# Attention heads: row-wise inverse sums by DMA through HBM, and products in the shared bank issued before the mixing

### What does this kernel compute?

```python
def gat_layer(x, graph, W, b):
    h = x @ W
    s = jnp.einsum('bnd,bmd->bnm', h, h) * graph
    s = jnp.where(s == 0.0, NEG_INF, s)
    a = jax.nn.softmax(s, axis=2)
    return jnp.einsum('bnm,bmd->bnd', a, h) + b
heads = jax.vmap(lambda W, b: gat_layer(flow_x, graph, W, b))(Wh, bh)
...
x = jax.nn.leaky_relu(cat, negative_slope=0.01)
out = gat_layer(x, graph, W_out, b_out)
```

### Which lines change?

The spread product, the diagonal and the copy `o_raw` are dropped. Instead SyncE issues two DMAs for each half: the four columns of inverse sums go to a line of 512 floats in HBM, and that line comes back broadcast to all 128 partitions (`rinv_rows`). VectorE multiplies it with `o_ps` directly, and that frees `o_ps`; this is placed at steps 3 and 7 of VectorE's loop, where it was at 4 and 8. `head_out` (steps 1 and 5) and the products for U (steps 2 and 3) are issued behind the scores, ahead of the mixing. The second bias moves on ScalarE from step 6 to 7, the copy of the values from 1 to 2, and `w_now` and `o_norm` get two slots.

```diff
-                USES = 7
-                SPREAD, CAT = (0, 4), (1, 5)
-                U, PROJ = (2, 3), 6
+                USES = 5
+                CAT, U, PROJ = (0, 3), (1, 2), 4
...
-                def spread(pe, p, at, half):
-
-                    pe.wait_ge(diag_ok, 2 * p + half + 1)
-                    pe.wait_ge(misc_used, at + SPREAD[half] + 1)
-                    for k in range(2):
-                        ins = nc.tensor.matmul(misc[:], ones_r[:], diag[:, k].rearrange("p j n -> p (j n)"),
-                                               start=(k == 0), stop=(k == 1))
-                    ins.then_inc(misc_ok, 1)
...
+                def head_out(pe, slot, p, at, half):
                     pe.wait_ge(w_ok, p + 1)
+                    pe.wait_ge(att.av_used, 2 * p + half + 1)
                     pe.wait_ge(misc_used, at + CAT[half] + 1)
...
+                def spread(sp, slot, half, inverted, used, count):
+
+                    wait_apart(sp, att.rinv_ok, inverted)
+                    wait_apart(sp, att.av_used, used)
+                    sp.dma_start(rinv_line[half].rearrange("(j n) -> n j", j=4),
+                                 att.rinv[:, slot, 4 * half:4 * half + 4],
+                                 allow_slow_non_contiguous=True).then_inc(line_ok[half], 16)
+                    wait_apart(sp, line_ok[half], 16 * count)
+                    sp.dma_start(rinv_rows[:, half], rinv_line[half].partition_broadcast(P)).then_inc(rows_ok[half], 16)
...
+                            spread(sp, 1 - s, 1, 2 * p + 1, 2 * p + 1, p + 1)
+                            spread(sp, s, 0, 2 * p + 2, 2 * p + 1, p + 1)
...
-                                    if j < 4:
-                                        att.mix_values(pe, 1 - s, 1, j, 2 * p, T * p - 1)
-                                    else:
-                                        if j == 4:
-                                            pe.wait_ge(values_ok, p + 1)
-                                        att.mix_values(pe, s, 0, j - 4, 2 * p + 1, T * p + 3)
-                                    if j in SPREAD:
-                                        spread(pe, p, at, j // 4)
-                                    elif j in CAT:
-                                        head_out(pe, p, at, j // 4)
-                                    elif j in U:
-                                        make_u(pe, at + j, j - 2, xx_next, p + 2)
-                                    elif j == 7:
-                                        project(pe, p, at, w_now[:, HID + 2:])
+                                    if j in (1, 5):
+                                        head_out(pe, 1 - s, p, at, j // 5)
+                                    elif j in (2, 3):
+                                        make_u(pe, at + U[j - 2], j - 2, xx_next, p + 2)
+                                    for quarter in (j % 4,):
+                                        if j < 4:
+                                            att.mix_values(pe, 1 - s, 1, quarter, 2 * p, T * p - 1)
+                                        else:
+                                            if quarter == 0:
+                                                pe.wait_ge(values_ok, p + 1)
+                                            att.mix_values(pe, s, 0, quarter, 2 * p + 1, T * p + 3)
+                                    if j == 7:
+                                        project(pe, p, at, w_now[:, 1 - s, HID + 2:])
...
-                def keep_sum(a, n):
-
-                    a.wait_ge(att.av_ok, n + 2)
-                    nc.scalar.activation(o_raw[:], att.o_ps[:], ACT.Copy).then_inc(att.av_used, 1)
...
-                                    if j == 4:
-                                        a.wait_ge(misc_used, at + SPREAD[0] + 2)
-                                        keep_sum(a, 2 * p)
-                                    if j in (2, 6):
-                                        add_bias(a, p, at + CAT[j // 4], j // 4)
-                                    if j == 1:
+                                    if j in (2, 7):
+                                        add_bias(a, 1 - s, p, at + CAT[j // 7], j // 7)
+                                    if j == 2:
...
-                                    if j == 8:
-                                        wait_apart(pool, misc_ok, at + SPREAD[1] + 1)
-                                        wait_apart(pool, att.rinv_ok, 2 * p + 2)
-                                        make_diag(pool, s, 0, 4 * p + 4)
...
-                def normalise(v, p, use, half):
-                    v.wait_ge(att.av_used, 2 * p + half + 1)
-                    v.wait_ge(misc_ok, use + 1)
-                    nc.vector.tensor_tensor(o_norm[:], o_raw[:], misc[:], ALU.mult).then_inc(misc_used, 1)
+                def normalise(v, p, half):
+
+                    v.wait_ge(att.av_ok, 2 * p + half + 1)
+                    v.wait_ge(rows_ok[half], 16 * p + (16 if half else 1))
+                    nc.vector.tensor_tensor(o_norm[:, half], att.o_ps[:], rinv_rows[:, half], ALU.mult)\
+                        .then_inc(att.av_used, 1)
...
-                                    if j == 4:
-                                        normalise(v, p, at + SPREAD[0], 0)
+                                    if j in (3, 7):
+                                        normalise(v, p, j // 7)
```

More of the change, by code:

```diff
@@ L964, in heads @@
                 m_now = sb("m_now", [P, P], F32R, ctx=ctx)
-                w_now = sb("w_now", [P, HID + 2 + O], ctx=ctx)
+                w_now = sb("w_now", [P, 2, HID + 2 + O], ctx=ctx)
                 cat = sb("cat", [P, N], ctx=ctx)
[L967 to L971, removed]
+                o_norm = sb("o_norm", [P, 2, HN], ctx=ctx)
+                rinv_rows = sb("rinv_rows", [P, 2, HN], ctx=ctx)
+                rinv_line = nc.dram_tensor("rinv_line", (2, HN), F32, kind="Internal").ap()
                 positive = sb("positive", [P, HN], ctx=ctx)
                 part = sb("part", [P, HN], ctx=ctx)
[L974 to L977, removed]
+                (batch_ok, values_ok, m_ok, w_ok, xx_high, u_high, cat_ok, proj_ok, zeroed) = sems(
+                    ctx, "batch_ok", "values_ok", "m_ok", "w_ok", "xx_high", "u_high", "cat_ok",
+                    "proj_ok", "zeroed_h")
+                line_ok = sems(ctx, "line_ok0", "line_ok1")
+                rows_ok = sems(ctx, "rows_ok0", "rows_ok1")
                 block = ctx.enter_context(nc.Block())
@@ L1015, in make_u @@
                         .then_inc(misc_ok, 1)
-                def spread(pe, p, at, half):
-                    pe.wait_ge(diag_ok, 2 * p + half + 1)
-                    pe.wait_ge(misc_used, at + SPREAD[half] + 1)
-                    for k in range(2):
-                        ins = nc.tensor.matmul(misc[:], ones_r[:], diag[:, k].rearrange("p j n -> p (j n)"),
-                                               start=(k == 0), stop=(k == 1))
-                    ins.then_inc(misc_ok, 1)
-                def head_out(pe, p, at, half):
+                def head_out(pe, slot, p, at, half):
                     pe.wait_ge(w_ok, p + 1)
+                    pe.wait_ge(att.av_used, 2 * p + half + 1)
                     pe.wait_ge(misc_used, at + CAT[half] + 1)
-                    nc.tensor.matmul(misc[:], w_now[:, 0:HID], o_norm[:], start=True, stop=True).then_inc(misc_ok, 1)
+                    nc.tensor.matmul(misc[:], w_now[:, slot, 0:HID], o_norm[:, half], start=True, stop=True)\
+                        .then_inc(misc_ok, 1)
                 def project(pe, p, at, w):
@@ L1037, in project, with _ @@
                     ins.then_inc(misc_ok, 1)
+                def spread(sp, slot, half, inverted, used, count):
[6 more added lines that the diff above has]
+                    sp.dma_start(rinv_rows[:, half], rinv_line[half].partition_broadcast(P)).then_inc(rows_ok[half], 16)
+                @block.sync
+                def _(sp):
+                    sp.wait_ge(att.start_ok, 5)
+                    sp.wait_ge(zeroed, 2)
+                    with sp.Fori(0, PASSES // 2) as i:
+                        for s in range(2):
+                            p = 2 * i + s
+                            spread(sp, 1 - s, 1, 2 * p + 1, 2 * p + 1, p + 1)
+                            spread(sp, s, 0, 2 * p + 2, 2 * p + 1, p + 1)
+                    p = PASSES
+                    spread(sp, 1, 1, 2 * p + 1, 2 * p + 1, p + 1)
+                    sp.wait_ge(rows_ok[0], 16 * p + 1)
+                    sp.wait_ge(rows_ok[1], 16 * p + 16)
                 @block.tensor
@@ L1081, in _ @@
                     for half in range(2):
-                        spread(pe, p, at + 2 * half - SPREAD[half], half)
-                        head_out(pe, p, at + 1 + 2 * half - CAT[half], half)
-                    project(pe, p, at + 4 - PROJ, w_now[:, HID + 2:])
+                        head_out(pe, 1, p, at + half - CAT[half], half)
```

(43 more changed lines are left out.)

### What does the profiler show before the change?

One profiled execution on the slowest core, in us unless ns is written; L12 is line 12 of the kernel. 1 busy time (PEld: TensorE's weight loads), 2 busy tenths in 40 slices (PEclk: granted clock), 3 DMA queues, 4 the chain that ended last, 5 costly groups with the idle time before them and its releaser, 6 DMA issues. The chain is left out here.

```text
span 2907.0 us, 45246 instructions
## 1 busy us (share of the span) xinstructions
PE 2639.0 (91%) x13002; PEld 1585.2 (55%) x13002; DVE 2372.0 (82%) x3670; ACT 1923.5 (66%) x3422; POOL 874.7 (30%) x907
## 2 busy tenths in 40 slices
PE   5989956899899999999989999999998998899588
PEld 4855535455555555555545555555555554555377
DVE  4267765799899899989989989998998996899822
ACT  4321142588788778878878878887887886677543
POOL 1000010444444344444434444443444444000100
PEclk9989978899999999999999999999999998899899
DMA  4000000000000000000000000000000000000001
GB/s 104 0 15 0 0 0 0 1 0 0 0 0 0 0 0 0 0 0 0 0 0 0 0 0 0 0 0 0 0 0 0 0 0 0 1 0 0 0 0 29
DMA packets 26301, 11.05 MB, mean 4 GB/s; under 512 B 23704, under 2 KB 25248, under 8 KB 26272
## 3 DMA queue, kind: packets, MB, share of 16 engines
q1 hardware_dynamic: 26272, 10.69, 1.6%
HBM read 8.59 MB, written 2.10 MB: 4 GB/s over the span
## 5 line engine op out<-in xcount | busy, mean ns | idle before, releaser
L937 ACT ACTIVATE scoreh<-scoreh,lowh 128x1024 f32<-128x1024 f32 x513 | 590.4, 1151 | 265.6 <-DVE lowh L924 257.3
L914 DVE TENSOR_TENSOR scoreh<-s_psh,adjs 128x1024 f32<-128x1024 f32 x514 | 627.0, 1220 | 99.6 <-PE s_psh L884 94.8
L924 DVE CUSTOM_DVE_ANT_0 scoreh<-scoreh,zeroh 128x1024 f32<-128x1024 f32 x513 | 689.3, 1344 | 0.0
L894 PEld LDWEIGHTS turnedh<-ident,scoreh 128*128 128x128 f32 x4096 | 469.7, 141 | 260.0 <-ACT prob_th L947 183.3
L894 PE MATMUL turnedh<-ident,scoreh 128*128 128x128 f32 x4096 | 544.3, 276 | 49.0 <-ACT prob_th L947 49.0
L904 PE MATMUL o_psh<-prob_th,valuesh 128*64 128x512 f32 x2064 | 557.8, 619 | 0.0
L947 ACT ACTIVATE prob_th<-turnedh 128x512 f32<-128x512 f32 x1024 | 546.0, 584 | 0.0
L883 PE MATMUL s_psh<-xx_hh,uh 128*128 (+1 forms) x1030 | 452.6, 439 | 1.4 <-DVE uh L1243 1.4
L884 PE MATMUL s_psh<-xx_lh,uh 128*128 (+1 forms) x1030 | 407.5, 396 | 0.0
L919 DVE TENSOR_SCALAR zeroh<-scoreh 128x1024 f32<-128x1024 f32 x514 | 363.9, 708 | 0.1
L1167 POOL TENSOR_TENSOR diag<-ident,rinv_split 128x512 fp32r<-128x512 f32 x260 | 272.8, 1071 | 18.6
(11 more groups left out here) (202 smaller groups left out, 3920.3 us busy)
## 6 DMA issues: line engine op xcount, KB each, us to landing
adjs<-in_adj SPq DMA_DIRECT2D x8, 512.0 KB, 7.2
res<-in_x SPq DMA_DIRECT2D x8, 256.0 KB, 4.9
out<-res SPq DMA_DIRECT2D x8, 256.0 KB, 2.6
w_heads<-in_L_gnn_Wh SPq DMA_DIRECT2D x2, 256.0 KB
w_rows<-in_L_gnn_weight SPq DMA_DIRECT2D x1, 512.0 KB, 4.8
w_rows<-in_L_gnn_weight SPq DMA_DIRECT2D x2, 256.0 KB, 5.6
wh_rows<-in_L_gnn_Wh SPq DMA_DIRECT2D x1, 256.0 KB
w_heads<-in_L_gnn_W_out SPq DMA_DIRECT2D x1, 256.0 KB
```

Source lines behind the costliest of these rows:

```text
L894: ins = nc.tensor.transpose(self.turned[k][:, m * P:(m + 1) * P], self.score[:, j % 4, c:c + P], ident[:])
L914: nc.vector.tensor_tensor(self.score[:, j % 4, :], self.s_ps[j % 2][:], adjs[:, j, :], ALU.mult)\
L924: nc.vector.tensor_tensor_reduce(self.score[:, j % 4, :], self.score[:, j % 4, :], self.zero[:, j % 2, :], 1.0, 3.0e38, ALU.add, ALU.min, ...
L937: nc.scalar.activation(self.score[:, j % 4, :], self.score[:, j % 4, :], ACT.Exp, scale=-1.0, bias=self.low[:, slot, j:j + 1], accum_out=s ...
```

### How fast was the old version?

| what | value |
| --- | --- |
| time, median of 3 runs | 2913.27 us (2910.2 to 2915.85) |
| the profiled execution's own time | 2909.11 us |
| its span | 2907.0 us |
| busy: PE / DVE / ACT / POOL | 2639.0 (91%) / 2372.0 (82%) / 1923.5 (66%) / 874.7 (30%) us |
| POOL `diag` L1167, whole span | 260 instructions, 272.8 us busy, mean 1071 ns |
| POOL `cat` L1174, whole span | 130 instructions, 199.5 us busy, mean 1535 ns |
| DMA | 26,301 packets, 11.05 MB, queue q1 1.6% of 16 engines' span |
| mean granted TensorE clock | 0.964 of full speed |

### What was predicted before the run?

TensorE was taken to set the heads stage's pace, VectorE close behind. From 2,913 us, 64 x (1.0 - 0.3) = 45 us plus about 13 us from a freer VectorE come off: 2,855 us, range 2,815 to 2,900.

### Faster or slower?

Slower: a run takes 2.7% more time than it did.

The changed kernel takes 2988.0 us (median of 4 runs, 2986.01 to 2993.83) against 2912.12 us before: a ratio of 1.0271, 95% interval 1.0257 to 1.0284, so 76 us slower. The forecast was 2,855 us.

The account below looks back on a forecast made before the run.

Parts of the forecast that it names:

- The DMA chain: Two DMAs in a row per half: about four steps (14 us) for one half, six for the other; expected hidden.
- the uncertain part: The 512 four-byte writes in the DMA chain, the doubt named beside expecting the DMAs hidden; no time given.
- The strongest way to the other side: DMA chain or project's late-bias wait over a microsecond beyond slack each pass: 32 us slower, 2,945 us; no separate chance.
- the gain of 1.0 us: TensorE, heads stage: both spread products removed, two gaps of 0.50 us make 1.0 us a pass, 64 us in all.
- the 0.12 for slower: Chance that the kernel gets slower, beside 0.83 for faster and 0.05 for within 0.2%.
- off the path: ScalarE loses two copies, claimed to lie off the path; no gain booked.
- What was given back: Waits on emptying o_ps, on U's low half and on the late bias: 0.1 to 0.2 us each, some 0.3 a pass.
- the forecast 0.7 us a pass: Heads stage, net of the spread products' removal and the waits given back: 64 x (1.0 - 0.3) = 45 us.
- a freer VectorE: VectorE, heads stage: about 13 us gained beyond the 45 us, as GpSimd's diag work goes.
- VectorE's time back from GpSimd: Mask, 1.344 us in the mean, 1.21 us without diag work beside it: at most 1.07 us a pass back.
- The 13 us booked for it: The forecast's gain from a freer VectorE in the heads stage, about 13 us.

### Why was the prediction wrong?

**The DMA chain was expected to be hidden; this is the step that failed, and it is the main cause.** Each half of a pass's 1,024 rows has its own chain of two DMAs, the write of the inverse sums to HBM and then the read that brings them back to all partitions. The prediction saw that the chain has about four of the pass's eight steps, 14 us, for one half and six for the other. It called the four-byte writes the uncertain part, put no time on the chain, and took it for hidden. For the second half, the one with four steps, 8.7 us passed in the median from the issue of the write to that of the read, and the read took another 5.0 us, at times up to 11.6 us: 13.8 us in the median and 20.1 us at most. That left no slack. With nobody waiting for the DMAs, all of them still issued, the kernel took 2895.64 us; the changed kernel takes 2988.0 us. So the late chain costs 92 us, against 18 us that the rest of the change saves (2895.64 us beside 2913.57 us for the kernel before). The trace shows the two ways in which it costs: 75.1 us in which VectorE waits for the rows, TensorE standing still behind it, and after a long one a clock at the lower level (0.63 granted in the 6 us behind a stall of 6 us).

**The slow part is the 4-byte piece, not the number of pieces.** One DMA of 512 pieces of 4 bytes took 9.9 us, one of 128 pieces of 4 bytes 8.1 us, one of 128 pieces of 16 bytes 1.4 us. With the 16-byte pieces, and the inverse sums left in the wrong order within a row, the kernel took 2895.65 us, with no wait for a DMA inside a pass. In the right order, with VectorE reading at a stride, it took 2924.71 us. The 4-byte packets themselves are quick: the second half's write had its last one at most 1.3 us after its issue, and the DMA engines moved nothing for the 7 us until it was seen to land. Why that takes so long stays open.

**A write close behind a read goes with the slow reads.** SyncE issues the first half's write soon after the second half's read. All 16 reads over 5.6 us in the changed kernel were reads of the second half with a 4-byte write issued 1.8 to 3.1 us behind them; of the 64 reads of the first half, whose next write came 6.6 us or more behind, none took over 5.3 us. The kernel whose rows nobody waits for (17 slow reads) and the one with 128 pieces of 4 bytes (6) show the same: every slow read is of the second half, with a write 0.95 to 3.00 us behind it. Such a write is not enough by itself, as most of the second half's reads, with a write as close behind them, took 3 to 5.6 us. In the runs with 16-byte pieces no read took over 5.5 us, but there no write came within 7 us behind a read either, so whether a 16-byte write so close would slow a read was not tried. The slow write thus seems to cost twice: by its own time, and by bringing the read next to the following write. Why the read's landing is then late was not tried either.

**The strongest way to the other side was named rightly, and its time came out too low.** The prediction had the chain last beyond its slack by over a microsecond in each pass, and made it 2,945 us from a cost of 1.5 us a pass less the gain of 1.0 us, with a chance inside the 0.12 for slower. The chain was late in some passes only, by up to 5.95 us before the end of the stage. In the mean this costs 1.33 us a pass, 31.00 against 29.67 us with 16-byte pieces, close to the 1.5 us by chance more than by the way it was thought of. The sum fell short because most of the gain of 1.0 us a pass was lost again elsewhere, and by a wait of 13.94 us behind the last pass.

**The removal of the spread products gave what was forecast, 1.0 us a pass.** A pass has eight steps; each begins on TensorE with eight transposes and has a quarter of the mixing near its end, and the spread products stood behind the mixing of steps 0 and 4. In the timeline of the kernel after, the mixing of step 0 and the transposes behind it (start us, duration us):

```profile
1509.59 1.08 PE L904 MATMUL o_psh<-prob_th,valuesh 128*64 128x512 f32 x4
...
1510.60 1.09 PE L894 MATMUL turnedh<-ident,scoreh 128*128 128x128 f32 x8
```

The transposes start 1.01 us after the mixing began, not 1.58 us as before, when the spread product stood between them. From start to start of the transposes, an undisturbed pass in us:

| step | before | after | after, 16-byte pieces, U behind the mixing |
| --- | --- | --- | --- |
| 0 | 3.53 | 2.96 | 2.96 |
| 1 | 3.86 | 3.81 | 3.82 |
| 2 | 3.48 | 3.43 | 3.54 |
| 3 | 3.47 | 4.23 | 3.47 |
| 4 | 3.47 | 2.97 | 3.58 |
| 5 | 3.86 | 3.87 | 3.87 |
| 6 | 3.45 | 3.02 | 3.01 |
| 7 | 3.87 | 4.34 | 4.34 |
| pass | 29.0 | 28.6 | 28.6 |

Steps 0 and 4, those of the spread products, gain 0.57 + 0.50 = 1.07 us. Step 6 gains another 0.43 us, which the prediction had at nothing: it took ScalarE's work for off the path. Before, TensorE waited for ScalarE's copy of the transposed blocks at the end of that step:

```profile
1521.63 1.14 PE L894 MATMUL turnedh<-ident,scoreh 128*128 128x128 f32 x8 [0.48 <-ACT prob_th L947]
```

After, the transposes have no idle time before them. Whether the later second bias on ScalarE or the faster mask on VectorE took this wait away was not tried apart. **What was given back was sized too small**: 0.3 us a pass forecast, 0.76 + 0.47 = 1.23 us lost in steps 3 and 7. The waits, in the timeline of the kernel after:

```profile
1506.63 1.08 PE L1026 MATMUL misch<-cat,w_now 128*64 128x512 f32 x4 [0.31 <-POOL cat L1159]
...
1520.41 0.50 PE L1011 MATMUL misch<-xx_hh,m_now 128*128 x1 [0.55 <-DVE uh L1216]
```

The second product for U, in step 3, waits for the low half of the first, and `project`, in step 7, waits for the concatenated half whose bias now comes a step later. With 16-byte pieces, moving the U product back behind the mixing did not help (2897.64 against 2895.65 us): step 3 fell to 3.47 us and step 4 rose to 3.58 us, because the mixing there then waits until VectorE has emptied `o_ps`. Both waits end with a piece of VectorE's work, so its order of work may be what sets this stretch; no run changed that order. Of the forecast 0.7 us a pass, and 0.2 us more from a freer VectorE, only 0.4 us remains.

**VectorE's time back from GpSimd came and bought nothing to be seen.** The mask fell from 1344 to 1235 ns, 8 x 0.109 = 0.87 us a pass; the forecast allowed 1.07 us at most. But VectorE's idle time before its multiplications by the graph rose from 86.5 us in the kernel before to 127.7 us with 16-byte pieces, in 1,700 us of each: the freed time turned into waiting for TensorE's scores. The 13 us booked for it cannot be found by themselves; a share may lie in the 0.43 us of step 6.

**The start of a batch was not looked at.** There the mixing waits 4.1 us, in the kernel with 16-byte pieces and the wrong order:

```profile
1728.89 1.98 PE L904 MATMUL o_psh<-prob_th,valuesh 128*64 128x512 f32 x4 [4.10 <-DVE o_norm L1224]
```

Before, ScalarE emptied `o_ps` at the end of step 7, before the batch turned over. Now VectorE does it, behind its work on the new batch's `xx`, and TensorE falls to the lower clock in the wait. The two passes at a turn take 30.4 + 37.0 us, where they took 28.2 + 37.6 us: 1.6 us more, seven times, 11 us. Over the whole stage the mean pass falls from 29.87 to 29.67 us only; times 64 that is 12 us, most of the 15 us that this run measured (2895.65 against 2910.18 us). Late chains lift the mean to 31.00 us.

### What carries over to other kernels?

The short DMA of this kernel had a price by the size of its pieces, not by its bytes or their number: look in a trace for a landing time of just that shape before counting it as hidden, and lay the data out so that a partition writes what it has in one piece. Where a chain has about as much time as it takes in the median, it is late at its slower occurrences, and the long ones cost more than the wait: behind a wait of 5.95 us that pass and the next took 9.1 us more than two others, as TensorE's clock had fallen. When an engine takes over the emptying of a PSUM bank, look at every place where that engine is behind, such as the turn of a batch; removing one wait next to it may only move the wait by a step.

### What did the runs show of the hardware that was not expected?

- A write of 4-byte pieces from SBUF to HBM took 8.1 us for 128 pieces and 9.9 us for 512, medians from issue to landing; 128 pieces of 16 bytes took 1.4 us. The 4-byte packets had moved 1.3 us after the issue in the second half's writes; for the 7 us after that the DMA engines showed no packet.
- A 256 KB broadcast read took 4.2 us in the median and at most 5.5 us in the runs with 16-byte pieces, where no write was issued within 7 us behind it. It took up to 12.1 us with a 4-byte write issued 1 to 3 us behind it on the same queue, and at most 5.6 us with one 3.4 us or more behind it in the first half's reads.
- A multiplication of 128 x 512 fp32 values from PSUM and SBUF took 0.675 us, and 1.064 us with the three operands walked in rows of 128, the SBUF input at a stride of 16 bytes.
- After about 6 us without work TensorE's mixing records took 1.98 us for four instead of 1.08 us, and the granted clock was back at 1.00 in the window that began 6 us later.
